# One gather of table rows with eight node figures and x in place of two per edge; x is copied into the table during counting, figures stored in six pieces

## The edit

`node_table` gets rows of 72 floats: eight figures, then the 64 features. While the counting runs, ScalarE's queue copies `x` into the table in 40 pieces of 2500 rows. Once the figures are there, SyncE stores them in six pieces, each behind the attribute load of one of the last six groups. The second stage then gathers one row of 72 floats per edge instead of one of 8 and one of 64. The lists of indices stay in SBUF whole, and the loops over gathers are written out. The figures 0 to 2 stay as square roots in the table, and VectorE inverts them per edge.

```diff
-    node_table = dram("node_table", [2 * P * LO, 8])
+    node_table = dram("node_table", [HI * LO, NF + D])          # NF = 8
...
 (first stage, SyncE)
+                    sp.dma_start(idx_dst[:].rearrange("p (s j) -> p s j", j=QJ), listing(dst_get)).then_inc(listed, 16)
                     for k in range(3):
                         sp.dma_start(dsts[:, k, :], dst_pad[k:k + EP].rearrange("(r c) -> r c", r=NS)).then_inc(once, 16)
...
-                            sp.dma_start(I[:, u, :].rearrange("p (h j) -> p h j", j=QJ),
-                                         edge_view(dst_get, t, u)).then_inc(S["idx"][u], 16)
...
+                    sp.dma_start(idx_src[:].rearrange("p (s j) -> p s j", j=QJ), listing(src_pad)).then_inc(src_listed, 16)
+                    early = HT + 2
+                    pieces = [(0, part) for part in range(4)] + [(1, part) for part in range(2)]
-                    with sp.Fori(1, NS // 2) as t:
+                    with sp.Fori(1, early) as t:
                         loads(t)
...
                     sp.wait_ge(table_ok, 1)
-                    sp.dma_start(node_table.rearrange("(b p l) f -> p b (l f)", b=2, p=P),
-                                 ntab[:].rearrange("p (b l) f -> p b (l f)", b=2)).then_inc(stored, 16)
+                    sp.wait_ge(roots, 1)
+                    for i, (b, part) in enumerate(pieces):
+                        loads_of(early + i // 2, i % 2)
+                        parts, width = min(P, HI - b * P), LO // (4 if b == 0 else 2)
+                        some = slice(part * width, (part + 1) * width)
+                        sp.dma_start(node_table[b * P * LO:(b * P + parts) * LO, 0:NF]
+                                     .rearrange("(p l) f -> p l f", l=LO)[:, some, :],
+                                     ntab[0:parts, b * LO:(b + 1) * LO, :][:, some, :]).then_inc(stored, 16)
...
 (first stage, ScalarE)
+                            if copying:
+                                some = bass.DynSlice(t * (2 * XR) + u * XR, XR)      # XR = 2500
+                                act.dma_start(node_table[some, NF:NF + D], x[some, :]).then_inc(S["xcopied"][u], 16)
...
-                    nc.scalar.activation(sq[:], sq[:], ACT.Sqrt, bias=bias[:, BZ:BZ + 1]).then_inc(roots, 1)
+                    nc.scalar.activation(ntab[:, :, 0:3].rearrange("p l f -> p f l"), sq[:], ACT.Sqrt,
+                                         bias=bias[:, BZ:BZ + 1]).then_inc(roots, 1)
...
 (first stage, VectorE)
+                    nc.vector.memset(ntab[:], 0.0)          # now at the start of the stage
...
-                    nc.vector.memset(ntab[:], 0.0)
...
-                    for k in range(3):
-                        nc.vector.reciprocal(ntab[:, :, k], sq[:, k, :])
...
 (second stage, GpSimd)
-                    with pool.Fori(0, NS // 2) as t:
+                    for t in range(NS // 2):
...
-                            for q in range(2 * QJ):
-                                nc.gpsimd.indirect_dma_start(
-                                    out=T[:, u, q, :], out_offset=None, in_=node_table[:, :],
-                                    in_offset=bass.IndirectOffsetOnAxis(ap=I[:, u, 0, q:q + 1], axis=0),
-                                ).then_inc(S["got"][u], 16)
-                            for q in range(2 * QJ):
-                                nc.gpsimd.indirect_dma_start(
-                                    out=GX[:, u, q, 0:D], out_offset=None, in_=x[:, :],
-                                    in_offset=bass.IndirectOffsetOnAxis(ap=I[:, u, 1, q:q + 1], axis=0),
-                                ).then_inc(S["gotx"][u], 16)
+                            for q in range(2 * QJ):
+                                nc.gpsimd.indirect_dma_start(
+                                    out=GX[:, u, q, 0:NF + D], out_offset=None, in_=node_table[:, :],
+                                    in_offset=bass.IndirectOffsetOnAxis(ap=idx_src[:, c + q:c + q + 1], axis=0),
+                                ).then_inc(S["got"][u], 16)
...
 (second stage, VectorE)
-                            nc.vector.tensor_copy(RES[:, :, bass.DynSlice((2 * t + u) * 2 * QJ, 2 * QJ)],
-                                                  T[:, u].rearrange("p q f -> p f q")).then_inc(S["copied"], 1)
+                            nc.vector.reciprocal(RES[:, 0:3, bass.DynSlice(q0, 2 * QJ)],
+                                                 GX[:, u, :, 0:3].rearrange("p q f -> p f q")).then_inc(S["inverted"], 1)
+                            nc.vector.tensor_copy(RES[:, 3:5, bass.DynSlice(q0, 2 * QJ)],
+                                                  GX[:, u, :, 3:5].rearrange("p q f -> p f q")).then_inc(S["copied"], 1)
```

More of the change, by code:

```diff
@@ L37 @@
 PAD_NODE = HI * LO - 1
+NF = 8
 CREDIT = 4
@@ L63, in build @@
     attr_pad = dram("attr_pad", [EP, EDGE_DIM])
-    src_get = dram("src_get", [EP], i32)
     dst_get = dram("dst_get", [EP], i32)
-    node_table = dram("node_table", [2 * P * LO, 8])
+    node_table = dram("node_table", [HI * LO, NF + D])
     tab = [dram(f"tab{i}", [EP + P, D]) for i in range(2)]
@@ L95, in build @@
     idx_out = sb("idx_out", [P, NQ], i32)
+    idx_src = sb("idx_src", [P, NQ], i32)
     a_src = sb("a_src", [P, NQ])
@@ L248, in _ @@
                     load(dst_pad[1 + N_EDGES:1 + EP].rearrange("(a b) -> a b", a=16), padi[:])
-                    load(src_get[0:N_EDGES].rearrange("(a b) -> a b", a=16), src.rearrange("(a b) -> a b", a=16))
-                    load(src_get[N_EDGES:EP].rearrange("(a b) -> a b", a=16), padz[:])
                     load(dst_get[0:N_EDGES].rearrange("(a b) -> a b", a=16), dst.rearrange("(a b) -> a b", a=16))
@@ L259, in _ @@
                         load(tab[k][EP:EP + P, :], zeros[:, 0:D])
+                    rest = HI * LO - N_NODES
+                    load(node_table[N_NODES:HI * LO, NF:NF + D].rearrange("(p a) d -> p a d", p=rest // 4),
+                         zeros[0:rest // 4, 0:4 * D].rearrange("p (a d) -> p a d", d=D))
                     sp.wait_ge(loaded, 16 * nw[0])
@@ L288, in build @@
         with stage(["onehot", "counted", "flipped", "flip_read", "chain"],
-                   ["idx", "got", "attr"], ["kept", "attr_kept"]) as (block, S, sbt, pst):
+                   ["got", "attr"], ["kept", "attr_kept", "xcopied"]) as (block, S, sbt, pst):
             step = S["chain"]
@@ L295, in build @@
             oh = sbt("oh", [P, UNR, 2, LO + 2 * P], f16)
-            I = sbt("I", [P, 2, 2 * QJ], i32)
+            idx_dst = sbt("idx_dst", [P, NQ], i32)
             G = sbt("G", [P, 2, 2 * QJ, AW])
@@ L314, in build @@
             valid, first_e = sbt("valid", [P, 2 * LO]), sbt("first_e", [P, 2 * LO])
-            ntab = sbt("ntab", [P, 2 * LO, 8])
+            ntab = sbt("ntab", [P, 2 * LO, NF])
             nothing = sbt("nothing", [P, HALF], f16)
@@ L331, in build, with listing @@
                 rows_ok = s2.enter_context(nc.semaphore("rows_ok"))
+                listed = s2.enter_context(nc.semaphore("listed"))
+                src_listed = s2.enter_context(nc.semaphore("src_listed"))
+                def listing(v):
+                    return v.rearrange("(s p j) -> p s j", p=P, j=QJ)
                 @block.sync
                 def _(sp):
+                    sp.dma_start(idx_dst[:].rearrange("p (s j) -> p s j", j=QJ), listing(dst_get)).then_inc(listed, 16)
                     for k in range(3):
@@ L341, in loads, with loads_of @@
                         for u in range(2):
-                            hold(sp, (S["flipped"], freed2(t, u, 1)))
-                            sp.dma_start(I[:, u, :].rearrange("p (h j) -> p h j", j=QJ),
-                                         edge_view(dst_get, t, u)).then_inc(S["idx"][u], 16)
[L345 to L349, removed]
+                            loads_of(t, u)
+                    def loads_of(t, u):
+                        hold(sp, (S["flipped"], freed2(t, u, 1)))
+                        av = edge_view(attr_pad.rearrange("e d -> (e d)"), t, u, EDGE_DIM)
+                        for h in range(2):
+                            sp.dma_start(G[:, u, h * QJ:(h + 1) * QJ, D:AW],
+                                         av[:, h, :].rearrange("p (j d) -> p j d", d=EDGE_DIM)
+                                         ).then_inc(S["attr"][u], 16)
                     loads(0)
@@ L354, in _ @@
                                      dst_pad[k:k + EP].rearrange("(s p j) -> p s j", p=P, j=QJ)).then_inc(nexts_in, 16)
-                    with sp.Fori(1, NS // 2) as t:
+                    sp.dma_start(idx_src[:].rearrange("p (s j) -> p s j", j=QJ), listing(src_pad)).then_inc(src_listed, 16)
+                    early = HT + 2
+                    pieces = [(0, part) for part in range(4)] + [(1, part) for part in range(2)]
+                    assert 2 * (NS // 2 - early) == len(pieces)
+                    with sp.Fori(1, early) as t:
                         loads(t)
@@ L365, in _ @@
```

(70 more changed lines are left out.)

## The program it belongs to

```python
deg_out = segment_sum(ones, src, n); deg_in = segment_sum(ones, dst, n)
dis      = rsqrt(deg_in + 1)                 # figure 0, layer 0
norm_src = clip(deg_out, 1) ** -0.5          # figure 1, layer 1
norm_dst = clip(deg_in, 1) ** -0.5           # figure 2, layer 1
# figures 3 and 4 of a node: its last and its first edge in the sorted list
msgs = (x * dis)[src]                        # first layer, then a segment sum over dst
# x[src] and x[dst] are kept per edge, and the figures of src per edge
```

## Baseline

| what | value |
| --- | --- |
| time, median of 3 runs | 11466.68 us |
| the profiled execution: its time, its span | 11462.3 us, 11460.5 us |
| GpSimd busy over the span | 7846.2 us (68%) |
| gathers of `x[dst]`, first stage: first and last start | 63.8 us, 632.9 us |
| last one-hot done, `ntab` cleared (L524) | 528.0 us, for 6.9 us |
| the three reciprocals of `ntab` (L546) | 19.4 us in all |
| last figure written to `ntab` (L553) | 570.11 us |
| store of `node_table` issued (L361) | 620.85 us |
| last transposes of the first stage start | 646.42 us |
| gathers of figures, second stage: first and last start | 659.7 us, 1650.1 us |

### Profiler output for the unedited kernel

The page is one execution under the profiler, slowest core; times in us unless marked ns, Lnnn a source line. Parts: engine busy times, 40 slices in busy tenths (PEclk is TensorE's granted clock), DMA queues, the critical chain, the costliest instruction groups (busy, mean ns, idle before and its releaser), DMA issues. The chain is left out here.

```text
span 11460.5 us, 163524 instructions
## 1 busy us (share of the span) xinstructions
PE 6998.6 (61%) x25019; PEld 4150.5 (36%) x25019; DVE 6231.5 (54%) x9660; ACT 3958.0 (35%) x7639; POOL 7846.2 (68%) x7615
## 2 busy tenths in 40 slices
PE   6711114456676767676767666653778888776444
PEld 3311112234344545454545444432343434332222
DVE  7811128878744444444444444444775444556777
ACT  1100012245533333333333333321454434565554
POOL 5767768766576767676767667676666767554555
PEclk9955556667766766676767677655788999998666
DMA  3333347778722222222222222234786767675222
GB/s 62 59 69 61 63 75 217 217 211 233 204 77 71 77 70 77 70 77 70 77 71 77 70 73 75 73 96 110 212 213 200 222 201 225 207 229 163 100 98 74
DMA packets 1054018, 1411.16 MB, mean 123 GB/s; under 512 B 430669, under 2 KB 677819, under 8 KB 1053560
## 3 DMA queue, kind: packets, MB, share of 16 engines
q1 hardware_dynamic: 636280, 950.37, 28.2%
q0 software_dynamic: 243264, 233.94, 11.0%
q10 hardware_dynamic: 174400, 226.15, 5.9%
HBM read 879.18 MB, written 536.54 MB: 124 GB/s over the span
## 5 line engine op out<-in xcount | busy, mean ns | idle before, releaser
L832 POOL DMA_INDIRECT G<-tab,I x3600 | 3458.0, 961 | 1365.4 <-issue 1073.8
L865 DVE TENSOR_TENSOR_SCAN ST<-K,ST,psT 64x512 f32<-64x512 bf16 x900 | 1143.4, 1270 | 566.5 <-PE psT L914 511.0
L914 PE MATMUL psT<-ident,M 128*64 128x128 f32 x3600 | 777.7, 374 | 855.6 <-issue 768.5
L1218 POOL DMA_INDIRECT G<-tab,idx_src_gl x800 | 972.7, 1216 | 374.2 <-issue 249.3
L1618 POOL DMA_INDIRECT G<-tab,idx_src_gf x800 | 786.3, 983 | 459.9 <-issue 246.1
L914 PEld LDWEIGHTS psT<-ident,M 128*64 128x64 f32 x3600 | 513.9, 151 | 1093.5 <-issue 1002.3
L1228 POOL DMA_INDIRECT out_y<-SR,IO x400 | 550.9, 1377 | 410.8 <-issue 363.1
L847 DVE TENSOR_TENSOR M<-G,a_src 128x256 f32<-128x256 f32 x900 | 358.4, 425 | 844.1 <-DMA G<-tab,I 829.1
L1806 DVE TENSOR_TENSOR_SCAN ST<-KW,ST,psG 64x512 f32<-64x512 bf16 (+1 forms) x300 | 384.7, 1282 | 626.9 <-ACT psG L1731 575.3
L921 PE MATMUL psB<-ident,ST 64*128 64x64 f32 x3600 | 638.1, 310 | 56.6 <-issue 56.6
L921 PEld LDWEIGHTS psB<-ident,ST 64*128 64x128 f32 x3600 | 499.0, 210 | 436.8 <-issue 436.8
(11 more groups left out here) (262 smaller groups left out, 17022.6 us busy)
## 6 DMA issues: line engine op xcount, KB each, us to landing
tab<-SR ACTq DMA_DIRECT2D x550, 256.0 KB
X<-state_X SPq DMA_DIRECT2D x200, 512.0 KB, 6.6
TOT<-totT SPq DMA_DIRECT2D x300, 256.0 KB, 5.3
state_X<-XO SPq DMA_DIRECT2D x150, 512.0 KB
K<-maskF SPq DMA_DIRECT2D x450, 128.0 KB
G<-tab,I POOLq DMA_INDIRECT x3600
tab<-SR SPq DMA_DIRECT2D x200, 256.0 KB
XS<-state_X SPq DMA_DIRECT2D x100, 512.0 KB
```

What stands on the lines that cost most here:

```text
L832: nc.gpsimd.indirect_dma_start(out=G[:, u, q, :], out_offset=None, in_=tin[:, :], in_offset=bass.IndirectOffsetOnAxis(ap=I[:, u, q:q + 1], ...
L865: nc.vector.tensor_tensor_scan(out=ST[:, u, h * HALF:(h + 1) * HALF], data0=K[:, u, h * HALF:(h + 1) * HALF], data1=psT[h][0:D, :], initia ...
L914: last = nc.tensor.transpose(psT[h][0:D, :].rearrange("f (p j) -> f j p", j=QJ)[:, j, :], M[:, h * QJ + j, :], ident[:])
L1218: nc.gpsimd.indirect_dma_start(out=G[:, u, q, D:P], out_offset=None, in_=tab[tab_in][:, :], in_offset=bass.IndirectOffsetOnAxis(ap=idx_all ...
```

## Expected

GpSimd's back-to-back gathers were taken to bound the second stage. From 11467 us, minus 480 for halved gathers, plus 35 for stores, 15 for the copy of x and 10 for the list, it predicted 11047 us, range 10980 to 11140 us.

## Timing with the edit

New time over old: 0.9666, so faster.

| | before | after |
| --- | --- | --- |
| time, median | 11467.51 us (4 runs) | 11077.11 us (4 runs, 11063.06 to 11085.18) |
| ratio to before | | 0.9666, 95% interval 0.9654 to 0.9679 |
| span of the profiled execution | 11460.5 us | 11081.4 us |
| first stage ends (the next stage's first DMA, `primer`, is issued) | 653.25 us | 751.30 us |
| second stage ends (the same sign) | 1678.76 us | 1295.93 us |

The account below looks back on a forecast made before the run.

Parts of the forecast that it names:

- GpSimd's gathers bound the second stage, and that halving them gives back about 480 us: Second stage: gathers follow back to back; 400 gathers of figures, 505 us, all on the path; about 480 us back.
- contention takes back 25 us of the 505 us of 400 gathers: Second stage: longer rows and denser stores may stretch a gather, as 944 to 1083 ns in the first; 25 us charged.
- two buffer slots suffice at twice the pace: Second stage: a group takes 10 us, against some 6 us from last gather to the transposes freeing its slot.
- the stores of the figures cost 35 us: First stage: six table pieces, 100352 writes of 32 bytes, take 100 to 140 us, ending at 650 to 690; 35 us charged.
- the stores start at about 550 us: End of first stage: table pieces start from about 550 us, as the memset and reciprocals before them are gone.
- the copy of x costs 15 us: First stage: copying 100000 rows of 256 bytes meets DMA engines 30% busy and gathers with little slack; 15 us.
- the list loaded first costs 10 us: Start of the first stage: loading the list first adds about 10 us.
- The feared five-fold price of small writes: First stage, rival: small writes cost some 5 ns each, stores last 500 us past counting; about 11490 us; slower given 0.02.

## Review

### Why the prediction was right in sum and wrong in its price for two stores

The kernel became 390 us faster because the second stage issues 400 gathers instead of 800: that stage alone gives back 480.9 us. The first stage pays 98.1 us of this, and two thirds of that come from two stores of figures that leave from 68 partitions.

- **The forecast that GpSimd's gathers bound the second stage, and that halving them gives back about 480 us: right.** The stage went from 1025.5 to 544.6 us. With a second gather per 128 edges put back it took 1029.4 us, so the number of gathers is the main cause of the whole gain. (The forecast let the gathers of the kernel before end at about 1652 us; that is the end of the gathers of figures, and the last gather of x ends at 1661.0. Its sum does not use this.)
- **The forecast that contention takes back 25 us of the 505 us of 400 gathers: the size came out, the mechanism did not.** The forecast let each gather grow longer. Its mean is 947 ns, as before. From the first to the end of the last of 400 gathers it took 514.9 us, 1.287 us each, where 800 had taken 1001.4 us, 1.252 each. These 14 us are three pauses of about 5 us each. Their cause stays open: the profile names nothing that GpSimd waited for, and with 800 gathers from the same written-out loops they did not come. The tail from the end of the last gather to the next stage grew from 17.7 to 25.9 us, 8 us more: VectorE can use the last rows 12.8 us after the last gather's end instead of 5.2. So the charge of 25 us met 22 us by luck.
- **The forecast that two buffer slots suffice at twice the pace: right.** GpSimd waited 1.8 us in all for transposes to free a slot.
- **The forecast that the stores of the figures cost 35 us: wrong, and this is the step that failed.** It put six pieces at 100 to 140 us from about 550 us on, at 1 to 1.4 ns per element, and applied this price to all 100352 elements. The first four pieces, from 128 partitions, kept to it: 65536 elements between their first issue at 575.9 and the fifth's at 633.5 us, 0.9 ns each. The last two, from 68 partitions, took from 633.5 to about 746 us for 34816 elements, 3.2 ns each, with hardly any other work left: from 650 to 695 us no engine was busy. The stage ended at 751.3 us. With the same elements cut into 64 + 4 partitions it ended at 685.0 us and the kernel took 11008.14 instead of 11077.11 us; all seven stores then took some 105 us, within the forecast's 100 to 140. So of the 98 us that the first stage paid, 66 are this uneven cut. The remaining 32 us are about half of the 60 us that the forecast charged the stage for stores, copy and list together. (The upper price of 1.4 ns came from one row store that lands 0.7 us later than the one before it; the third of these stores lands at 4.8 us, only 0.2 us later still, so that such differences are a weak source.)
- **How many engines a piece uses.** The trace's records of the semaphore that these stores raise show it: when each of the first four pieces lands, the semaphore gets 16 entries (17 with the fourth, about when the fifth is issued); from 694.1 to 697.0 us, when the fifth lands, it gets 5, of which one, at 695.55, comes just after the sixth is issued. When each piece of 64 partitions lands in the kernel with the even cut, it gets 16 again. The Trainium skill, page "DMA: Bandwidth & Descriptors", section "Why a DMA increments its semaphore by 16 and not by 1", gives a rule: a DMA uses the largest number of engines up to 16 that divides the slowest dimension of both its sides. By that rule 68 partitions run on 4 engines and 64 on 16; the entries agree, and the times go the same way, 3.2 ns per element against 0.9.
- **The forecast that the stores start at about 550 us, once memset and reciprocals are out of the way: half right.** The last figure was written at 556.5 us instead of 571.2. The first piece was issued at 575.9 only, since it stands in SyncE's order behind attribute loads that wait for earlier transposes. The gain of 15 us in the table was lost there.
- **The forecast that the copy of x costs 15 us: direction right, size too high.** The DMA share in the counting rose from 0.30 to 0.64, but the gathers kept their mean (1083 and 1085 ns), and the span from the first to the last one-hot grew by 4.7 us. No run leaves out the copy alone.
- **The forecast that the list loaded first costs 10 us: about right.** The first one-hot started 7.2 us later, and the last gather of the first stage 7.1 us later. The clearing of `ntab`, 6.9 us on VectorE and now at the start of the stage, is not what sets this: VectorE still waits 2.6 us after it for the edge list, whose load is issued 6.4 us later.

The sum was 30 us too low (11047 against 11077 us). In the first stage the uneven cut cost 66 us that the forecast did not have, and its other charges were 28 us too high, which covered part of it; that the sum came so near is partly luck. With the even cut the kernel was 39 us under the forecast. The feared five-fold price of small writes, some 5 ns each, did not come for well-spread pieces, but the 68-partition pieces went some way towards it. That rival's time of about 11490 us does not follow from its own terms: stores of 500 us from 550 us on would end 400 us after the old end of the stage, and with the forecast's other terms this gives about 11410 us, still faster than before.

### What to carry to other kernels

Where one engine issues gathers back to back, count the gathers, not their bytes: joining two tables so that one gather brings both rows halved the stage here, and copying the larger table cost little here (the counting it ran under grew by 4.7 us). Cut each store by a number of partitions that divides well, 64 + 4 rather than 68, above all a store that no other work hides. And place a store where the issuing queue can reach it as soon as its data is ready.

### What the runs showed of the hardware

- In the second stage a gather of 128 rows held GpSimd for 944 to 952 ns on average, whether the row had 32, 256 or 288 bytes; in the first stage a row of 256 bytes took 1083 to 1085 ns.
- Stores of 32-byte elements to HBM went at 0.9 ns per element from 128 partitions and at 3.2 ns from 68; the landing of a piece shows as 16 entries on its semaphore from 128 or 64 partitions, and as 4 from 68.
- A DMA issue can hold its queue: behind a piece of 17408 small elements from 68 partitions the next two issues on SyncE's queue took 60 us, where such a pair took 1.2 us behind the first piece of 128 partitions and 9.7 to 13.4 us behind the next three.
- The DMA share of a window can pass 1.00: it was 1.15 from 600 to 650 us in the changed kernel. It sums the time of packets, so a share of 0.46 is no proof that half of the engines are at work.
